# Moving the side steps of a fused attention, expert and time-mixing kernel to other thirds of units

## What was changed

The tables of slots are replaced: nearly every side step of modes 0 to 6 gets other thirds on one or more engines. Operations, shapes, buffers, semaphores and the units themselves stay. The diff below shows the steps of the attention, the routing, time mixing and channel mixing on TensorE, with their partners on the other engines where they belong together; the other tables change in the same form.

```diff
 # TensorE, attention
-                if slot == (20, 33, 0, 16)[mode]:
+                if slot == (20, 34, 0, 16)[mode]:
...
-                if slot == (23, 38, 1, 27)[mode]:
+                if slot == (30, 37, 0, 27)[mode]:
                     pe.wait_ge(sig["a_g"], n + 1)
                     scores(n, 0, (0, 1), (0, P))
-                if slot == (32, 41, 6, 30)[mode]:
+                if slot == (36, 40, 6, 30)[mode]:
                     probs(n, 0, 3)
-                if slot == (33, 41, 1, 30)[mode]:
+                if slot == (36, 40, 0, 30)[mode]:
                     scores(n, 1, (2,), (0,))
-                if slot == (35, 41, 6, 30)[mode]:
+                if slot == (38, 40, 6, 30)[mode]:
                     pe.wait_ge(sig["a_v"], n + 1)
                     values(n, 0, (0, 1), (0, P))
-                if slot == (38, 43, 6, 32)[mode]:
+                if slot == (40, 41, 6, 32)[mode]:
                     probs(n, 1, 3)
-                if slot == (38, 43, 1, 34)[mode]:
+                if slot == (41, 42, 1, 34)[mode]:
                     scores(n, 2, (3,), (0,))
-                if slot == (40, 45, 6, 35)[mode]:
+                if slot == (45, 42, 6, 35)[mode]:
                     values(n, 1, (2,), (0,))
...
 # TensorE, routing: logits, then counts of the selection
-                if slot == (28, 27, 29, 33, 28, 32, 20, 28)[mode]:
+                if slot == (32, 26, 29, 30, 25, 33, 21, 28)[mode]:
...
-                if slot == (36, 39, 39, 46, 36, 43, 31, 30)[mode]:
+                if slot == (41, 40, 41, 46, 37, 44, 33, 30)[mode]:
                     pe.wait_ge(sig["r_sel"], q + 1)
...
 # TensorE, time mixing: the key product (entries are modes 1, 2, 3)
-                if slot == (30, 31, 34)[mode]:
+                if slot == (27, 30, 31)[mode]:
...
                     if cmix is None:
                         pe.wait_ge(sig["r_lg"], q + 1)
                     mixed_product(m, 0, M_K, t_xk).then_inc(sig["t_kps"], 1)
...
 # VectorE, routing: the shift of the softmax (r_lg)
-                if slot == (29, 26, 26, 30, 25, 30, 19, 26)[mode]:
+                if slot == (30, 24, 29, 28, 22, 32, 17, 26)[mode]:
...
 # VectorE, channel mixing: f_xk and f_xr (entries are modes 2 to 5)
-                if slot == (22, 29, 38, 31)[mode]:
+                if slot == (23, 27, 35, 32)[mode]:
...
 # ScalarE, channel mixing: the copy of f_xk
-                if slot == (25, 31, 38, 34)[mode]:
+                if slot == (29, 27, 38, 35)[mode]:
...
```

More of the change, by code:

```diff
@@ L493, in att_step @@
             def att_step(n, slot, mode):
-                if slot == (5, 6, 8, 8)[mode]:
+                if slot == (5, 15, 8, 8)[mode]:
                     rsqrt(a_rs[:, :], a_ve[:, :], "a_vedone", n + 1, "a_rstd")
             def pro_step(q, slot, mode):
-                if slot == (10, 9, 5, 10, 8, 0, 0, 31)[mode]:
+                if slot == (13, 6, 3, 11, 6, 11, 2, 31)[mode]:
                     rsqrt(r_rs[:, :], r_ve[:, :], "r_vedone", q + 1, "r_rstd")
-                if slot == (24, 21, 26, 25, 26, 34, 30, 31)[mode]:
+                if slot == (29, 19, 28, 28, 38, 42, 32, 31)[mode]:
                     pool.wait_ge(sig["r_xT"], q + 1)
@@ L506, in time_begin @@
             def time_begin(m, slot, mode):
-                if slot == (2, 0, 1)[mode]:
+                if slot == (0, 0, 2)[mode]:
                     rsqrt(t_rs[:, :], t_ve[:, :], "t_ve", 2 * m + 2, "t_rstd")
-                if slot == (20, 15, 18)[mode]:
+                if slot == (19, 13, 19)[mode]:
                     pool.wait_ge(sig["t_h"], m + 1)
                     pool.tensor_tensor(t_d[:, :], t_h[:, 1:1 + S], t_h[:, 0:S], ALU.subtract).then_inc(sig["t_d"], 1)
-                if slot == (31, 29, 31)[mode]:
+                if slot == (29, 29, 32)[mode]:
                     pool.wait_ge(sig["t_pp"], m + 1)
@@ L517, in time_begin @@
                     pool.tensor_tensor(t_eb[:, 0, :], t_pp[:, 0:S], maxima(m), ALU.subtract).then_inc(sig["t_b0"], 1)
-                if slot == (34, 33, 40)[mode]:
+                if slot == (34, 31, 42)[mode]:
                     pool.wait_ge(sig["t_expa"], m + 1)
@@ L524, in channel_step @@
             def channel_step(m, slot, mode):
-                if slot == (17, 36, 41, 42)[mode]:
+                if slot == (41, 43, 38, 47)[mode]:
                     kept(pool, m)
@@ L528, in channel_step @@
                         .then_inc(sig["f_x"], 1)
-                if slot == (14, 15, 22, 9)[mode]:
+                if slot == (7, 15, 20, 16)[mode]:
                     rsqrt(a_rs[:, :], a_ve[:, :], "f_ve", m + 1, "f_rstd")
-                if slot == (16, 21, 30, 29)[mode]:
+                if slot == (20, 21, 30, 29)[mode]:
                     pool.wait_ge(sig["f_h"], m + 1)
@@ L585, in att_step @@
             def att_step(n, slot, mode):
-                if slot == (14, 26, 0, 7)[mode]:
+                if slot == (14, 22, 0, 7)[mode]:
                     if n > 0:
@@ L590, in att_step @@
                         normalise(a_xn, chunk(n), a_rs, a_sh, "a_xn")
-                if slot == (17, 28, 0, 7)[mode]:
+                if slot == (16, 35, 0, 7)[mode]:
                     act.wait_ge(sig["a_tr"], n + 1)
@@ L595, in att_step @@
                     act.activation(a_xT[:, 0:S], pu[:, :], ACT.Copy).then_inc(sig["a_xT"], 1)
-                if slot == (19, 32, 5, 16)[mode]:
+                if slot == (26, 35, 5, 16)[mode]:
                     act.wait_ge(sig["a_gps"], n + 1)
@@ L600, in att_step @@
                     act.activation(wide(a_v[:, :, :]), pu[:, :], ACT.Copy).then_inc(sig["a_v"], 1)
-                if slot == (29, 39, 5, 22)[mode]:
+                if slot == (32, 38, 5, 28)[mode]:
                     att_exp(n, 0, (0, 1), (0, P))
-                if slot == (33, 39, 7, 26)[mode]:
+                if slot == (38, 40, 7, 28)[mode]:
                     turn_probs(n, 0, 3)
                     att_exp(n, 1, (2,), (0,))
-                if slot == (36, 39, 7, 28)[mode]:
+                if slot == (39, 40, 7, 28)[mode]:
                     turn_probs(n, 1, 3)
-                if slot == (41, 45, 7, 39)[mode]:
+                if slot == (44, 44, 7, 39)[mode]:
                     att_exp(n, 2, (3,), (0,))
-                if slot == (46, 48, 7, 39)[mode]:
+                if slot == (47, 48, 7, 39)[mode]:
                     turn_probs(n, 2, 4)
@@ L628, in pro_step @@
             def pro_step(q, slot, cmix, mode):
-                if slot == (23, 23, 23, 29, 19, 23, 13, 8)[mode]:
+                if slot == (22, 16, 20, 22, 17, 22, 11, 8)[mode]:
                     vectors_loaded()
@@ L632, in pro_step @@
                     normalise(r_xn, chunk(sequence(q)), r_rs, r_nm, "r_xn")
-                if slot == (25, 23, 24, 29, 26, 29, 16, 19)[mode]:
+                if slot == (27, 22, 22, 24, 20, 32, 18, 19)[mode]:
                     act.wait_ge(sig["r_tr"], q + 1)
@@ L658, in time_begin @@
             def time_begin(m, slot, q, mode):
-                if slot == (14, 8, 16)[mode]:
+                if slot == (12, 9, 13)[mode]:
                     vectors_loaded()
@@ L662, in time_begin @@
                     normalise(t_hn, chunk(m), t_rs[:, T:2 * T], t_nm[:, T:2 * T], "t_hn")
-                if slot == (20, 13, 20)[mode]:
+                if slot == (19, 13, 20)[mode]:
                     vectors_loaded()
@@ L671, in time_begin @@
                                    scale=vec[:, LN1_W:LN1_W + 1]).then_inc(sig["t_h"], 1)
-                if slot == (28, 31, 33)[mode]:
+                if slot == (29, 31, 31)[mode]:
                     act.wait_ge(sig["t_kps"], m + 1)
@@ L675, in time_begin @@
                     act.activation(t_k[:, :], pq[:, :], ACT.Copy).then_inc(sig["t_k"], 1)
-                if slot == (36, 32, 36)[mode]:
+                if slot == (31, 33, 37)[mode]:
                     act.wait_ge(sig["t_vps"], m + 1)
@@ L683, in time_begin @@
                     act.activation(t_r[:, :], pq[:, :], ACT.Tanh, scale=0.5).then_inc(sig["t_r"], 1)
-                if slot == (36, 33, 37)[mode]:
+                if slot == (35, 34, 38)[mode]:
                     act.wait_ge(sig["t_a0"], m + 1)
@@ L702, in channel_step @@
                                    scale=vec[:, LN2_W:LN2_W + 1]).then_inc(sig["f_h"], 1)
-                if slot == (39, 36, 43, 38)[mode]:
+                if slot == (39, 34, 42, 40)[mode]:
                     relu_square(m, 0, pv)
-                if slot == (39, 36, 43, 38)[mode]:
+                if slot == (39, 34, 44, 42)[mode]:
                     act.wait_ge(sig["f_rec"], m + 1)
                     act.activation(f_tr, pu[:, :], ACT.Tanh, scale=0.5).then_inc(sig["f_tr2"], 1)
-                if slot == (39, 36, 43, 39)[mode]:
+                if slot == (39, 35, 44, 42)[mode]:
                     relu_square(m, 1, pv)
-                if slot == (39, 44, 43, 42)[mode]:
+                if slot == (42, 45, 44, 44)[mode]:
```

(84 more changed lines are left out.)

18 lines of the change are left out of this document (9 added, 9 removed).

## What the kernel has to compute

```python
x = x + attention(layernorm(x), W_Q, W_K, W_V)          # causal, one head of 128
x = x + experts(layernorm(x))                           # layer 0
x = x + time_and_channel_mix(layernorm(x))              # wkv scan, then relu(key)^2
x = x + experts(layernorm(x))                           # layer 1

def experts(x):            # 32 experts of hidden size 64, top 4, capacity 4*P//E
    w, i = top_k(softmax(x @ Wg), 4)
    return sum(swiglu(x, W1[e], W2[e], W3[e]) * w_e for e in chosen) + swiglu(x, Ws1, Ws2, Ws3)

def time_and_channel_mix(x):
    k, v, sr = xk @ Wk.T, xv @ Wv.T, sigmoid(xr @ Wr.T)  # of layernorm and its shift by one token
    x = x + (sr * wkv(k, v)) @ Wo.T
    return x + sigmoid(xr @ Wrec.T) * (square(relu(xk @ Wkey.T)) @ Wval.T)
```

## The kernel as it stood

| what | value |
|---|---|
| median of three runs | 827.98 us |
| the profiled execution | 826.83 us |
| its span in the profile | 825.0 us |
| TensorE matmul busy | 805.2 us, 98% |
| TensorE weight load busy | 602.5 us, 73% |
| VectorE busy | 675.5 us, 82% |
| ScalarE busy | 539.6 us, 65% |
| GpSimd busy | 605.8 us, 73% |
| granted clock of TensorE | 1.0 |

### Profiler output for the unedited kernel

How to read it: one execution, slowest core, us unless ns; L and a number is a source line. 1 busy time by engine, 2 the same in 40 slices (tenths; PEclk the granted TensorE clock), 3 DMA queues, 4 the chain that set the end, 5 groups by cost and what they waited for, 6 DMA issues and landing times. The chain is left out here.

```text
span 825.0 us, 12544 instructions
## 1 busy us (share of the span) xinstructions
PE 805.2 (98%) x3782; PEld 602.5 (73%) x3782; DVE 675.5 (82%) x1533; ACT 539.6 (65%) x1008; POOL 605.8 (73%) x469
## 2 busy tenths in 40 slices
PE   7899999999999999999999999999999999999997
PEld 4577877767667677677778777787777767888785
DVE  5887677898897988988897988969888799686655
ACT  3576686776668757578365785748666675677453
POOL 2178788768858687599686887868797696967775
PEclk9999999999999999999999999999999999999999
DMA  9052725425245062450634506444363424425542
GB/s 323 22 128 56 153 52 106 103 54 116 52 106 116 17 144 61 106 127 5 139 83 102 128 26 145 95 95 108 71 146 73 101 65 104 96 57 122 124 112 76
DMA packets 49332, 80.73 MB, mean 98 GB/s; under 512 B 3281, under 2 KB 14545, under 8 KB 48881
## 3 DMA queue, kind: packets, MB, share of 16 engines
q1 hardware_dynamic: 48976, 79.72, 42.1%
q10 hardware_dynamic: 288, 0.20, 0.1%
HBM read 75.19 MB, written 4.72 MB: 97 GB/s over the span
## 5 line engine op out<-in xcount | busy, mean ns | idle before, releaser
L490 POOL TENSOR_TENSOR m_h<-m_v,m_wb 128x512 f32<-128x512 f32 x256 | 355.8, 1400 | 130.6 <-DVE m_v L1221 55.4
L580 ACT ACTIVATE m_th<-pa 128x512 f32<-128x512 f32 x240 | 142.1, 595 | 140.2 <-PE pa L847 137.0
L1221 DVE TENSOR_TENSOR m_v<-m_th,pb 128x512 f32<-128x512 f32 x224 | 150.8, 676 | 29.8 <-ACT m_th L580 20.4
L845 PE MATMUL pa<-m_xh,w1h 128*128 128x512 f32 x272 | 150.4, 553 | 1.3 <-DVE m_v L1224 0.9
L337 POOL TENSOR_TENSOR m_hl<-m_h,m_hh 128x512 fp32r<-128x512 f32 x84 | 112.0, 1333 | 34.0 <-ACT m_hh L745 33.8
L745 ACT ACTIVATE m_hh<-m_h 128x512 fp32r<-128x512 f32 x171 | 107.0, 626 | 22.4 <-POOL m_h L490 22.0
L845 PE MATMUL pb<-m_xh,w3h 128*128 128x512 f32 x272 | 114.7, 422 | 0.6 <-DVE m_v L1221 0.5
L846 PE MATMUL pa<-m_xl,w1h 128*128 128x512 f32 x272 | 107.9, 397 | 0.0
L846 PE MATMUL pb<-m_xl,w3h 128*128 128x512 f32 x272 | 107.7, 396 | 0.0
L847 PE MATMUL pb<-m_xh,w3l 128*128 128x512 f32 x272 | 107.5, 395 | 0.0
L847 PE MATMUL pa<-m_xh,w1l 128*128 128x512 f32 x272 | 107.5, 395 | 0.0
(11 more groups left out here) (273 smaller groups left out, 1627.8 us busy)
## 6 DMA issues: line engine op xcount, KB each, us to landing
m_wb<-w_scratch SPq DMA_DIRECT2D x126, 512.0 KB, 6.8
x_sb<-in_x SPq DMA_DIRECT2D x8, 256.0 KB, 7.2
m_wb<-in_w SPq DMA_DIRECT2D x2, 1024.0 KB, 6.9
x_out<-x_sb SPq DMA_DIRECT2D x7, 256.0 KB, 7.0
u_scratch<-t_u SPq DMA_DIRECT2D x6, 256.0 KB, 2.9
t_u<-u_scratch SPq DMA_DIRECT2D x6, 256.0 KB, 3.0
f_kk<-in_w SPq DMA_DIRECT2D x1, 1024.0 KB, 9.9
w_scratch<-r_wT SPq DMA_DIRECT2D x16, 64.0 KB, 1.5
```

Of the source, the lines that this page charges most:

```text
L490: pool.tensor_tensor(hidden(g, p), gated(g, p), m_wb[:, p % (GRING * GP), :], ALU.mult).then_inc(sig["m_h"], 1)
L580: ins = act.activation(m_th[:, p % 2, :], pa[p % 2][:, :], ACT.Silu)
L845: pe.matmul(ps[:, :], high[:, p, :], xh, start=True, stop=False)
L1221: dve.tensor_tensor(gated(g, p), m_th[:, r, :], pb[r][:, :], ALU.mult).then_inc(sig["m_v"], 1)
```

## A guess before measuring

The prediction took TensorE to bound the kernel from the opening to the last unit, so only its waits could go: 3 + 1.3 + 0.7 = 5 us off 828, thus 823 us, with a range of 811 to 834.

## Measured

The edit hardly moved the run time (-0.28%).

The kernel after takes 825.2 us, the median of nine runs (823.17 to 826.93), against 827.31 us for the kernel before (nine runs, 826.05 to 828.77). The ratio is 0.9972 with a 95% interval of 0.9959 to 0.9985: 2.1 us or 0.28% faster, inside the forecast range of 811 to 834 us, and a smaller gain than the forecast one of 5 us to 823 us. It lies in the band that the prediction called within 0.3%.

A forecast was written before the change was run, and what follows sets the result against it.

The forecast's parts named there:

- within 0.3%: Whole kernel: the class of outcome in which the time changes by no more than 0.3%, chance 0.21.
- TensorE sets the time: Whole kernel: TensorE is busy 49.98, 49.18 and 49.30 of 50 us in three stretches, so only its waits can go.
- 3 us off iterations 2 to 5: Attention beside time mixing: 3 of 5.2 us of waits go, as scores and transposes start one or two thirds earlier.
- 4.7 us of waiting in place: Iterations 2 to 5: values' weight loads still wait 4.7 of 9.9 us, the first product staying right behind its transposes.
- The forecast of the slower side: Iterations 2 to 5: new waits at two products add 10 us without the gain; chance of a slower kernel 0.29.
- The key product of time mixing: Iterations 2 to 5: one third behind the router's logits, needing VectorE's softmax shift between; new wait of about 1.5 us.
- the second values product: Attention in iterations 2 to 5: at third 42 behind 41, before 45 behind 43; new wait of about 1 us.
- the worst case: Whole kernel: 838 us if the new waits come over four iterations without the gain; 832 us with it partly paid.
- 2 us off the iterations with channel mixing: Channel mixing's 300 us: half the selection wait goes, about 1.3 us, and some 0.7 us of small gate waits.
- moving channel mixing's mixed input (f_xk) earlier: Channel mixing: worth little, since ScalarE's 11.3 us of waiting for f_xk is off the path while TensorE stays busy.
- the likeliest class: Whole kernel: faster by over 0.3%, chance 0.50.

## Review

### Why the prediction was right in direction and range, and where its steps failed

A third is a third of a unit, the place at which a side step stands in its engine's list. Iterations 2 to 5 hold the attention beside time mixing, iterations 6 to 13 channel mixing, and the selection is VectorE's choice of experts, which TensorE's routing counts need.

**The main cause.** The kernel became 2.1 us faster since TensorE waits less in iterations 6 to 12, above all no longer for the selection (2.3 us in iterations 6 to 11), and not more since iterations 2 to 5 gave part of it back. With only iterations 6 to 12 at the new thirds the kernel took 824.35 us against 827.09, 2.7 us less. With everything new but iterations 2 to 5 it took 823.5 us against 827.43, 3.9 us less; the full change gives 2.1, so the new thirds of iterations 2 to 5 cost about 1.7 us by the medians, and 1.5 us in the traces. Iterations 6 to 11, before and then after (length, busy time of TensorE, weight loads, VectorE, ScalarE and GpSimd):

```profile
343.40:640.20 296.80, 295.15 (x1397) 225.07 (x1396) 253.74 (x534) 194.35 (x357) 234.46 (x173) 1.00 0.45 99
```

```profile
344.10:638.30 294.20, 294.20 (x1399) 224.90 (x1398) 238.97 (x533) 202.46 (x363) 227.24 (x172) 1.00 0.43 97
```

**TensorE sets the time: held.** Its busy time stayed (805.2 and 805.6 us), and the span fell by 2.7 us, by gaps alone. More work on another engine did not show by itself: ScalarE was busy 9.3 us more, and its eight more table loads (52 against 44) alone are 8 x 1.283 = 10.3 us. Two of them stand in each of iterations 6, 8 and 10, which became shorter all the same. VectorE was busy 20 us less, 14.8 us of it in iterations 6 to 11; whether that took away TensorE's wait for the selection stays open. The line of the table loads ahead of the units' silu after (22 before the change):

```profile
L580 ACT ACT_TABLE_LOAD x26 | 33.4, 1283 | 0.5
```

The Trainium skill, "ScalarE activation tables: per-element evaluation and per-set limits", section "What a function is on this engine", puts two functions of different sets 1283 ns apart; the trace agrees to the nanosecond.

**3 us off iterations 2 to 5: failed, in sign.** The prediction left 4.7 us of waiting in place, as that of the attention's first values product behind its transposes, and expected 3 us of the other waits to go, because scores and transposes start earlier. The 4.7 us were those of the third values product, at the end of the iteration. TensorE in iteration 3 before, with the wait, and after, without it:

```profile
233.88 0.60 PE L960 MATMUL pu<-ident,a_p 128*128 128x128 f32 x4
...
235.91 1.16 PE L970 MATMUL pu<-a_v,a_pT 128*128 128x128 f32 x8 [0.73 <-ACT a_pT L626]
```

```profile
226.84 0.52 PE L960 MATMUL pu<-ident,a_p 128*128 128x128 f32 x3 [0.21 <-DVE x_sb L1318]
...
236.00 1.05 PE L970 MATMUL pu<-a_v,a_pT 128*128 128x128 f32 x8
```

The four transposed blocks (x4) show that it is the last tile. The change gave them one third more ahead of the product, and 0.9 us of each iteration went, as did the 3.1 us that the weight loads of the next unit had waited for VectorE's gate. But the waits of the transposes, which were to shrink, grew from 2.1 to 6.5 us over the four iterations. The second transposes (x3 in the second fence) now stand one third behind their scores, where two were: their weight loads wait 1.0 us for the exponentials, and TensorE loses 0.4 us (they start 0.80 us behind the start of a plain float32 product, which takes 0.43 us). At the first transposes it is 0.6 us of waiting and 0.3 us lost. The projection behind the transposes of the attention's normalised rows starts 0.4 us late, since ScalarE's copy for it stands behind other work. The sum over iterations 2 to 5 came out at +0.9 us beside the kernel before, not -3.

**The forecast of the slower side: half right.** The key product of time mixing was to lose 1.5 us an iteration, and lost about 0.2; the second values product was to lose 1 us, and lost less than 0.1. For the latter the place was nearly right, the attention's second tile, but the wait was one link earlier, at the transposes. How tight that chain is was shown by putting the second transposes and values product later again: the third tile's links then waited about 1 us each, iterations 3 to 5 grew by 1.7 us each, and the kernel took 832.83 us against 827.43. The range does not follow from the sums either: 838 us, the worst case that the prediction names, lies outside it, and 811 us is 17 us less, where all the waits that it lists come to 12.6 us.

**2 us off the iterations with channel mixing: right mechanism, too small, and the rest of the path was missing.** The wait of the routing counts for the selection went entirely (2.3 us in iterations 6 to 11 and 0.4 in iteration 12, where half was forecast). In the trace iterations 6 to 13 lost 3.9 us. Two things were not in the sum. Half of that hangs on a handover: with 6 to 11 alone at the new thirds, iteration 12 took 55.2 us instead of the 53.1 that it takes with its own steps new too, and the kernel took 826.88 us against 827.02. And the forecast held moving channel mixing's mixed input (f_xk) earlier to be worth little, since ScalarE's wait for it was off the path. But in iterations 7, 9 and 11 the first key product now stands three thirds earlier, and it needs operands made from f_xk. In iteration 11 VectorE had the last of them ready at 36.8 us from the start before the change and at 33.8 after it, and the product started at 36.9 and 34.3. With softmax and counts of iterations 7, 9 and 11 put back, this operand came 1.0 us later into iteration 11, TensorE waited up to 0.9 us before the product, and the kernel took 826.88 us against 827.02, so that the gain was gone. What moving f_xk is worth alone was not measured.

So the total stayed inside the range with the help of luck, by two errors that partly cancel: 3 us that did not come in iterations 2 to 5, and nearly 2 us more than forecast behind them. The gain of 2.1 us is less than half of the forecast 5, and the likeliest class, faster by over 0.3% (0.50), was missed by little. Not settled is which single table removed the selection's wait. With only the routing of iterations 7, 9 and 11 moved, TensorE waited 3.2 us for another partner, and the kernel took 847.9 us against 827.43; with this routing alone put back in the kernel after, the engines wait for each other in a circle, and there is no time. With three of its entries put back (exponential, sum and counts) the wait stayed away, so its going does not hang on these three, and VectorE's lighter load remains a candidate.

### What to carry to other kernels

Where side steps are threaded through a stream that sets the time, read from the trace which link of which tile waits (the number of blocks tells them apart), and ask of each new slot which links of its chain come nearer together. A chain that ends with the iteration gives back at a later link what is won at an earlier one. Test stages alone and together: iterations 6 to 11 and iteration 12 gave 0.1 and 0.7 us alone, neither clear of noise, and 2.7 us together (1.9 to 4.0).

### What the runs showed of the hardware

**0.1 us decides over 1.1 us.** In iterations 9 and 11 of the kernel after, VectorE's product of the time mix (line 1446) and GpSimd's weighting (line 490, released by a DMA) start within about 0.1 us of each other. VectorE and GpSimd in iteration 9, in the kernel after, and in the same code with iterations 2 to 5 put back:

```profile
498.94 0.68 DVE L1446 TENSOR_TENSOR t_xr<-t_eb,t_bb 128x512 f32<-128x512 f32 x1
499.05 2.96 POOL L490 TENSOR_TENSOR m_h<-m_v,m_wb 128x512 f32<-128x512 f32 x2 [4.01 <-DMA m_wb<-w_scratch]
```

```profile
497.43 1.31 POOL L490 TENSOR_TENSOR m_h<-m_v,m_wb 128x512 f32<-128x512 f32 x1 [3.80 <-DMA m_wb<-w_scratch]
497.53 1.77 DVE L1446 TENSOR_TENSOR t_xr<-t_eb,t_bb 128x512 f32<-128x512 f32 x1
...
499.95 0.50 PE L845 MATMUL pb<-m_xh,w3h 128*128 128x512 f32 x1 [1.04 <-DVE m_v L1221]
```

Where VectorE is first, or at most 0.02 us behind, it takes 0.68 us; where GpSimd is 0.06 to 0.16 us ahead, VectorE takes 1.77 us, its gate comes late, and TensorE waits 1.0 us. In the six traces with these thirds in iterations 7, 9 and 11, all six iterations with GpSimd at 5.91 to 5.98 us from the start of the iteration showed 1.77 us, and all twelve with GpSimd at 6.04 us or later 0.68. VectorE started at 6.04 to 6.08 us. Iterations 9 and 11 took 47.4 us in the kernel after and 48.5 in the one with iterations 2 to 5 put back. The profiled execution of the kernel after had the short form twice, and lies 1.2 us under the median of its runs. The Trainium skill, "SBUF — State Buffer", section "Who interferes with whom", says that issue order decides who blocks, for a VectorE instruction with two SBUF inputs against a GpSimd instruction that reads SBUF; this case agrees, with VectorE at 0.68 or 1.77 us by the order, and GpSimd at 1.3 to 1.4 us where it was first and 1.7 to 1.9 us where it started level with VectorE or up to 0.11 us behind.

**The same wait lowers the clock or leaves it.** With only the routing of iterations 7, 9 and 11 moved, TensorE stood for 3.1 to 3.2 us in each of the three. In iteration 7 the granted clock was 0.50 (1.2 GHz) in the 2.5 us behind the wait and 0.58 in the next 3.6 us; the matmuls of a unit then started 0.43 us apart instead of 0.23. In iteration 11 it was 0.51 in 3.4 us that began 0.7 us behind the wait. In iteration 9 it stayed at 1.00 in the 6 us behind as long a wait, and this iteration was the shortest of the three (52.7 us against 55.3 and 54.3). The kernel lost 20 us, of which the waits themselves are 9.5; the slower matmuls are part of the rest.
